# Sending one batch's tokens to their experts by indirect DMA, and gating inside the attention loop

### What does this kernel compute?

```python
# x: 2 x 512 x 256; S = 1024, HEADS = 16, DHEAD = 64, E = 8 experts
def xattn(latents, context):
    lat, ctx = layer_norm(latents), layer_norm(context)      # with gains and biases
    q = heads(lat @ Wq); k, v = split(heads(ctx @ Wkv)); k = apply_rope(k, cos, sin)
    attn = softmax(clip(q @ k.T * DHEAD ** -0.5, -11, 11))
    return merge(attn @ v) @ Wo + bo

def ffn(x):
    logits = xt @ wg; probs = softmax(logits)
    mask = one_hot(argmax(probs), E)
    locations = cumsum(mask, axis=0) - mask                  # rank of a token in its expert
    mask = mask * (locations < C)                            # C = T // E
    gate = sum(probs * mask, axis=-1)
    dispatch = mask[:, :, None] * one_hot(sum(locations * mask, -1), C)[:, None, :]
    exp_in = einsum('tec,th->ech', dispatch, xt)
    exp_out = einsum('ech,efh->ecf', exp_in, W) + b[:, None, :]
    return einsum('tec,ecf->tf', gate[:, None, None] * dispatch, exp_out)

x = x + xattn(_layernorm(x), ctx_1024)
x = x + ffn(_layernorm(x))       # C is 128: T is 1024 here
```

### What does the change do?

The first batch's output projection is done in units 9 to 12, its layer norm in units 13 and 14, and its gating in units 14 and 15. Its normalised tokens are then written by four indirect DMAs into a DRAM table of 128 rows for each expert (rows of the table are zeroed first), the table is loaded, each expert multiplies its own 128 rows alone, the results with bias go to a second table, and four indirect DMAs gather them by token. The second batch is computed as before, through all experts. The ring of exponentials has four slots. Before the loop, the first two chunks' exponentials, clips and sum stand ahead of the second batch's last x rows on ScalarE and VectorE, and the first query and key terms of VectorE stand ahead of four context tiles. The output bias is added to x by an accumulating DMA.

```diff
-        P_SLOTS = 6
+        P_SLOTS = 4
@@ SyncE, in unit 8; then in unit 14; then after the loop
+                if u == PAIRS:
+                    sp.wait_ge(q_done, PAIRS)
+                    for h in range(2):
+                        for k in range(KT):
+                            r = 4 * h + 2 * k
+                            sp.dma_start(late[h][:, k, 0:N].rearrange("p (r n) -> p r n", n=DIM),
+                                         Wo_v[:, r:r + 2, :]).then_inc(wo_loaded, 16)
...
-                    sp.dma_start(wo_sb[:, :, :], Wo_v).then_inc(tail_loaded, 16)
+                    sp.wait_ge(v_done, V_PIECES * GROUPS)
                     sp.dma_start(W_nat[:, :, :], W_v).then_inc(W_loaded, 16)
...
             spread_sums(LAST)
+            sp.wait_ge(rows_sent, 16 * NTB)
+            sp.dma_start(rows[:, :, :], sent_rows[0:SPARE, :].rearrange("(e p) n -> p e n", p=PART)).then_inc(rows_loaded, 16)
+            sp.wait_ge(rows_made, E // 2)
+            sp.dma_start(made_rows.rearrange("(e p) n -> p e n", p=PART), made[:, :, :]).then_inc(rows_stored, 16)
@@ GpSimd, in and after the loop
+                if w == 2:
+                    pool.dma_start(x_sb[:, :, :], bo_b[:, :].unsqueeze(1).broadcast_to([PART, NT, DIM]),
+                                   accum_op=ALU.add).then_inc(bias_added, 16)
...
+            pool.wait_ge(rows_zeroed, 16)
+            pool.wait_ge(slots_made, 1)
+            for t in range(NTB):
+                pool.indirect_dma_start(sent_rows, bass.IndirectOffsetOnAxis(ap=to_slot[:, t:t + 1], axis=0),
+                                        x_1n0[:, t, :], None).then_inc(rows_sent, 16)
+            pool.wait_ge(rows_stored, 16)
+            for t in range(NTB):
+                pool.indirect_dma_start(got[:, t, :], None, made_rows,
+                                        bass.IndirectOffsetOnAxis(ap=from_slot[:, t:t + 1], axis=0)).then_inc(rows_got, 16)
@@ ScalarE, before the loop
             high_k(0, 1)
+            exp_scores(0)
+            exp_scores(1)
+            high_v_weights(1)
             for g in range(CTX_TURNS, TURNS):
                 scale_turned(1, g)
-            high_v_weights(1)
-            exp_scores(0)
-            exp_scores(1)
@@ VectorE, in the loop
-                    if jj == 2 and w < UNITS:
+                    if jj == 2 and w < LAST:
                         rope_terms(w, 1)
...
+                    if jj == 3 and 0 <= u - FIRST_WO < NTB:
+                        add_first(u - FIRST_WO)
+                    if jj == 0 and u == FIRST_WO + NTB:
+                        first_var()
+                    if jj == 2 and u == FIRST_WO + NTB:
+                        normalise_first()
+                    if jj == 3 and w == LAST:
+                        low_k(LAST, 1)
+                    if jj == 1 and u == LAST:
+                        choose(0)
+                    if jj == 3 and u == LAST:
+                        make_gates(0)
+                        choose_slots()
@@ VectorE, after the loop
+            for g in range(4):
+                low_W(g)
             invert_sums(LAST)
...
             norm_heads(LAST)
+            for g in range(4):
+                low_rows(g)
+            for t in range(NTB + 2, NT):
+                add_part(t)
+            x1_stats()
+            for ep in range(2):
+                make_rows(ep)
+            x1_normalise()
+            for ep in range(2, E // 2):
+                make_rows(ep)
+            low_x1T()
             choose(1)
+            make_gates(1)
+            weigh_tokens()
             add_experts(NTB)
+            add_experts(NTB + 1)
+            finish_first()
...
@@ TensorE
+            def wo_first(t):
+                pe.wait_ge(wo_loaded, 64)
+                pe.wait_ge(heads_normed, PAIRS)
+                pe.wait_ge(den_copied, FIRST_WO + t)
+                for r in range(PAIRS):
+                    last = nc.tensor.matmul(den_ps[:, 0:DIM], attn_T[:, r, t * PART:(t + 1) * PART], wo_pair(r),
+                                            start=(r == 0), stop=(r == PAIRS - 1))
+                last.then_inc(wo_first_done, 1)
...
+            def turn_sent(g):
+                k, h = divmod(g, 2)
+                pe.wait_ge(rows_loaded, 16)
+                pe.wait_ge(W_low, E)
+                for n in range(4):
+                    last = nc.tensor.transpose(psum[:, g, n * PART:(n + 1) * PART], rows[:, 4 * h + n, k * PART:(k + 1) * PART],
+                                               ident[:, :])
+                last.then_inc(rows_turned, 1)
...
+            def weigh_sent(ep):
+                pe.wait_ge(rows_low, 4)
+                for e in (2 * ep, 2 * ep + 1):
+                    cols = slice(e * CAP, (e + 1) * CAP)
+                    terms = [(a[:, k, cols], w_[:, k, e, :]) for k in range(KT) for a, w_ in
+                             ((rowsT_h, WT_h), (rowsT_h, WT_l), (rowsT_l, WT_h))]
+                    for n, (a, w_) in enumerate(terms):
+                        last = nc.tensor.matmul(psum[:, ep, e % 2 * DIM:(e % 2 + 1) * DIM], a, w_,
+                                                start=(n == 0), stop=(n == len(terms) - 1))
+                last.then_inc(rows_weighed, 1)
@@ TensorE, in the last units, and after the loop
+                    if jj == 2 and 0 <= u - FIRST_WO < NTB:
+                        wo_first(u - FIRST_WO)
+                    if jj == 2 and w == LAST:
+                        turn_first()
+                    if jj == 0 and w == UNITS:
+                        gate_logits(0)
+                    if jj == 2 and w == UNITS:
+                        ranks(0)
...
+            for g in range(4):
                 turn_W(g)
             pe.wait_ge(o_copied, UNITS)
             pe.wait_ge(den_copied, UNITS)
             wo_part(NTB)
             wo_part(NTB + 1)
...
+            for g in range(4, E):
                 turn_W(g)
+            for g in range(4):
+                turn_sent(g)
+            wo_part(NTB + 2)
+            wo_part(NTB + 3)
             wo_last()
+            for ep in range(E // 2):
+                weigh_sent(ep)
+            turn_x1()
+            gate_logits(1)
+            experts(NTB)
+            ranks(1)
+            experts(NTB + 1)
+            turn_weights()
+            experts(NTB + 2)
+            experts_bias()
+            experts(NTB + 3)
```

More of the change, by code:

```diff
@@ L123, in xattn_moe_kernel @@
         rank_w = sb("rank_w", [PART, E])
+        shifted, expd, first, weight = [sb(name, [PART, NT, E]) for name in ("shifted", "expd", "first", "weight")]
+        x_1n0 = sb("x_1n0", [PART, NTB, DIM])
+        zeros = sb("zeros", [PART, DIM])
+        slot0_of = sb("slot0_of", [PART, E])
+        spare_i = sb("spare_i", [PART, NTB], I32)
+        spare = sb("spare", [PART, NTB])
+        keep = sb("keep", [PART, NTB, E])
+        slot_e = sb("slot_e", [PART, NTB, E])
+        kept = sb("kept", [PART, NTB])
+        gate_kept = sb("gate_kept", [PART, NTB])
+        slot = sb("slot", [PART, NTB])
+        slot_any = sb("slot_any", [PART, NTB])
+        to_slot = sb("to_slot", [PART, NTB], I32)
+        from_slot = sb("from_slot", [PART, NTB], I32)
         logit = sb("logit", [PART, NT, E])
@@ L140, in xattn_moe_kernel @@
         WT_l = over("WT_l", [PART, KT, E, DIM], ctx_space + w_bytes, FP32R)
[L141 to L152, removed]
+        W_nat = over("W_nat", [PART, E * KT, DIM], raw_space)
+        late = [over(f"late_{n}", [PART, KT, BATCH * N], x_space + n * 4 * KT * BATCH * N) for n in range(2)]
+        x_1T0 = over("x_1T0", [PART, KT, N], ctx_space)
+        kb = 1024
+        x_1 = over("x_1", [PART, NTB, DIM], k_space)
+        x_1n = over("x_1n", [PART, NTB, DIM], k_space + 4 * kb)
+        x_1T = over("x_1T", [PART, KT, N], k_space + 8 * kb)
+        x_1Th = over("x_1Th", [PART, KT, N], k_space + 12 * kb, FP32R)
+        acc = over("acc", [PART, NT, DIM], k_space + 16 * kb)
+        rows = over("rows", [PART, E, DIM], k_space + 24 * kb)
+        rowsT_h = over("rowsT_h", [PART, KT, E * CAP], k_space + 32 * kb, FP32R)
+        rowsT_l = over("rowsT_l", [PART, KT, E * CAP], k_space + 40 * kb, FP32R)
+        made = over("made", [PART, E, DIM], k_space + 48 * kb)
+        got = over("got", [PART, NTB, DIM], k_space + 56 * kb)
+        x_1Tl = over("x_1Tl", [PART, KT, N], k_space + 60 * kb, FP32R)
+        acc_odd = over("acc_odd", [PART, 2, DIM], rot_space)
+        weight_T = over("weight_T", [E, N], rot_space + 4 * kb)
         psum = es.enter_context(nc.psum_tensor("psum", [PART, 8, BANK], FP32))
@@ L237, in v_bank, with out_half, turned_first, wo_pair @@
             return piece_bank(pieces_before(2 * group - 1 + p // 2) + (1, 4)[p % 2])
+        def out_half(t):
+            return psum[:, 4 + t // 2, (t % 2) * DIM:(t % 2 + 1) * DIM]
+        def turned_first(k):
+            return piece_bank(pieces_before(LAST) + (3, 2)[k])
+        def wo_pair(r):
+            return late[r // 4][:, r % 4 // 2, r % 2 * DIM:(r % 2 + 1) * DIM]
```

(200 more changed lines are left out.)

293 lines of the change are left out of this document (99 added, 194 removed).

### What does the profiler show before the change?

The page is one execution under the profiler, slowest core; times in us unless marked ns, Lnnn a source line. Parts: engine busy times, 40 slices in busy tenths (PEclk is TensorE's granted clock), DMA queues, the critical chain, the costliest instruction groups (busy, mean ns, idle before and its releaser), DMA issues.

```text
span 485.8 us, 7076 instructions
## 1 busy us (share of the span) xinstructions
PE 454.2 (93%) x2540; PEld 291.2 (60%) x2540; DVE 402.7 (83%) x684; ACT 239.6 (49%) x322; POOL 136.5 (28%) x166
## 2 busy tenths in 40 slices
PE   0658999999999999999999999999999999999997
PEld 0647655656565555556565655555554656988875
DVE  5799887889898988887898889888878584777866
ACT  1759554656556555556564565556554343512000
POOL 4535313344351705232322415142323200000000
PEclk9979899999999999999999999999999999999999
DMA  8814115123322514052242316041322900000011
GB/s 198 225 65 45 16 19 97 31 37 57 75 45 23 120 12 66 9 122 43 25 85 48 50 17 130 2 67 17 50 44 23 281 23 23 23 1 0 2 43 43
DMA packets 36273, 28.00 MB, mean 58 GB/s; under 512 B 16744, under 2 KB 30064, under 8 KB 36240
## 3 DMA queue, kind: packets, MB, share of 16 engines
q0 software_dynamic: 6320, 8.53, 15.5%
q1 hardware_dynamic: 29920, 19.03, 13.6%
HBM read 17.98 MB, written 1.11 MB: 39 GB/s over the span
## 4 chain that ended last, share of the span: by engine, by line
PE 77%; DVE 10%; ACT 5%; DMA 4%; issue 3%; POOL 1%; SPq 0%; DVEq 0%; ACTq 0%
PE psum L1000 21%; PE psum L987 18%; PE psum L1131 9%; PE psum L948 8%; PE psum L971 6%; PE psum L929 5%; PE psum L1009 3%; DMA k_rot<-k_sin 3%; PE psum L1043 2%; DVE probs L686 2%; DVE psum_acc L697 2%; ACT psum_acc L390 1%; PE psum L1036 1%; DMA attn_T<-in_ctx_dram 1%; DVE bn L574 1%
## 5 line engine op out<-in xcount | busy, mean ns | idle before, releaser
L350 POOL DMA_DIRECT2D k_rot<-k_sin x128 | 112.5, 1494 | 234.7 <-DVE k_rot L656 234.7
L457 ACT ACTIVATE probs<-psum 128x1024 f32<-128x1024 f32 x128 | 126.0, 1024 | 25.3 <-PE psum L987 25.3
L697 DVE TENSOR_TENSOR psum_acc<-psum_acc,probs 128x1024 f32<-128x1024 f32 x96 | 117.4, 1223 | 2.2
L1000 PE MATMUL psum<-probs,v_sb 128*64 128x512 f32 x512 | 116.9, 598 | 0.0
L686 DVE TENSOR_SCALAR probs<-probs 128x1024 f32<-128x1024 f32 x128 | 89.1, 706 | 31.2 <-ACT probs L457 31.2
L1000 PEld LDWEIGHTS psum<-probs,v_sb 128*64 128x64 f32 x512 | 33.9, 136 | 66.3 <-issue 60.3
L987 PE MATMUL psum<-q_hi,k_hi 64*128 64x512 f32 x256 | 57.5, 446 | 4.5 <-ACT probs L457 3.4
L987 PE MATMUL psum<-q_hi,k_lo 64*128 64x512 f32 x256 | 50.9, 393 | 0.0
L987 PE MATMUL psum<-q_lo,k_hi 64*128 64x512 f32 x256 | 50.8, 393 | 0.0
L987 PEld LDWEIGHTS psum<-q_hi,k_hi 64*128 64x128 f32 x256 | 24.0, 184 | 41.5 <-issue 30.3
L971 PE MATMUL psum<-wv_h,ctxT_h 128*128 128x256 f32 x128 | 36.5, 285 | 0.0
(11 more groups left out here) (136 smaller groups left out, 731.2 us busy)
## 6 DMA issues: line engine op xcount, KB each, us to landing
k_rot<-k_sin POOLq DMA_DIRECT2D x128, 64.0 KB, 3.5
rden_b<-rden_scratch SPq DMA_DIRECT2D x32, 128.0 KB, 3.1
attn_T<-in_ctx_dram SPq DMA_DIRECT2D x4, 512.0 KB, 6.9
wqk_raw<-in_L_xattn_Wq_dram SPq DMA_DIRECT2D x8, 256.0 KB, 3.3
wqk_raw<-in_L_xattn_Wkv_dram SPq DMA_DIRECT2D x8, 256.0 KB, 4.2
wv_raw<-in_L_xattn_Wkv_dram SPq DMA_DIRECT2D x8, 256.0 KB, 4.4
W_nat<-in_L_ffn_W_dram SPq DMA_DIRECT2D x1, 2048.0 KB, 12.2
x_sb<-in_x_dram SPq DMA_DIRECT2D x2, 512.0 KB, 4.9
```

The lines of the kernel that those rows point to most:

```text
L350: pool.dma_start(k_rot[to, half, :], k_sin[of, half, :], accum_op=ALU.add).then_inc(k_swapped[half], 16)
L457: nc.scalar.activation(probs[:, c % P_SLOTS, :, :], scores[c % 2], ACT.Exp, scale=SCALE).then_inc(exp_done, 1)
L697: nc.vector.tensor_tensor(psum_acc[:, u % 2, :], prev, chunk(c), ALU.add).then_inc(summed, 1)
L1000: last = nc.tensor.matmul(o_ps[head_rows(h), :], v_sb[:, u // 2 % 2, j, at + h * DHEAD:at + (h + 1) * DHEAD], probs[:, c % P_SLOTS, h, :], ...
```

### How fast was the old version?

| | before |
|---|---|
| time, median of 3 runs (lowest, highest) | 488.19 us (487.78, 490.36) |
| profiled execution: its time | 487.64 us |
| profiled execution: span of the trace | 485.8 us |
| TensorE matmuls busy | 454.2 us, 93% |
| VectorE busy | 402.7 us, 83% |
| ScalarE busy | 239.6 us, 49% |
| GpSimd busy | 136.5 us, 28% |

### What happened to the run time?

Run time went up by 0.52%.

| | before | after |
|---|---|---|
| time, median of 11 runs each (lowest, highest) | 488.19 us (487.52, 490.36) | 491.17 us (488.76, 493.16) |
| ratio after to before, 95% interval | | 1.0052 (1.0031 to 1.0074) |
| profiled execution: time, span | 487.64, 485.8 us | 492.68, 490.6 us |
| TensorE matmuls busy | 454.2 us, 93% | 445.6 us, 91% |
| VectorE busy | 402.7 us, 83% | 390.5 us, 80% |

The account below looks back on a forecast made before the run. The prediction took TensorE to bound both the loop and the tail. It summed -16.5 (work saved) + 8 (wait) - 2 (start) + 2 (slots and gating) to about -8.5 us, so 479.5 us, between 471 and 489.

Parts of the forecast that it names:

- The saved TensorE work: First batch's experts: 21.9 us and 1.92 us of bias matmuls removed, 5.5 and about 1.8 us added; net about 16.5 us.
- TensorE bounds both stretches, so moved work costs the same: Loop and tail: TensorE sets the pace, so first-batch work moved from tail into loop costs the same; only removed work pays.
- One wait of 8 us, for the rows: After the last chunk's clipping: TensorE has about 8 us of work to fill 16 us of sends and loading; 8 us charged.
- The round trip: Sending the first batch's rows to the table, say 9 us, and loading 1 MB back, say 7 us.
- Four slots and gating in the loop, 2 us: In the loop: four probability slots in place of six, with some 10 us of VectorE gating work, cost about 2 us.
- The way to a loss that the prediction named: In the loop: VectorE can't hold the pace with four slots; 17 us lost, about 494.5 us; chance of slower 0.17.
- The first exponentials, 2 us: At the start: exponentials ahead of the second batch's x rows give about 2 us.

### Why was the prediction wrong?

The prediction was 479.5 us (471 to 489), the time 491.17 us against 488.19 us before: it forecast the wrong direction. (Its terms add up to -8.5 us, which from 488.19 us is 479.7 us.)

**The main cause.** The change takes about 17 us of work from TensorE but leaves it without work in places where it had been full, and TensorE is no longer what sets the end there. The last unit, which lost 7.2 us of output projection, still took 12.99 us (13.14 before): TensorE waited 3.9 us for VectorE's choice of experts. The tail, from the last unit's sums to the end, with some 19.6 us less for TensorE to do, 2.8 of it moved into the loop, became only 5.9 us shorter: 7.5 us of waits on its chain, and 6.2 us by which matmuls in it ran longer, most of that at half the granted clock. Filling the gaps with idle transposes, which removes no wait, brought the time to 486.8 us; loading the expert weights behind the attention sums as well brought it to 483.8 us, 0.9% faster than before. So the falls of the clock behind the gaps, and the wait that those loads caused, are what turned the change into a loss. What keeps it another 4.3 us from the forecast no run took apart: in the trace of that kernel TensorE still waits 3.0 us (1.0 for the heads, 0.9 for the partial sums, 0.6 for the rows, 0.5 for the weighing), and its idle transposes stand where it waited before.

**The saved TensorE work: right.** The forecast counted 16.5 us net for sending tokens to one expert each in place of all eight. From the chains: experts and biases of four tiles, 22.2 + 1.9 us, and the turned weights, 0.4 us, went; the sent rows' transposes took 1.97 us and their 48 matmuls 5.75 us. That is 16.8 us.

**"TensorE bounds both stretches, so moved work costs the same": this step failed.** It was true of the loop, where the four moved projections cost 3.5 to 3.6 us a unit, as in the kernel before. It was not true of the stretches that the work left. In the last unit VectorE has the clips and sums of eight chunks, and now the choice of experts between them; TensorE was busy for 9.38 of 13.30 us. In its midst VectorE stood still for 3.2 us, for a transfer of sums: the 4 KB store ahead of it took 7.61 us because 2 MB of expert weights and 1 MB of biases had been issued just before it on the same queue. With the loads behind, it took 1.4 us and the last unit 7.95 us. The Trainium skill says in "DMA: Bandwidth & Descriptors", section "Queues, rings and completion order", that on each DMA engine the descriptors of a ring are consumed in ring order. The two landing times agree. In the kernel before, such a store took 8.7 us behind the load of the expert weights, but it lay under 7.2 us of projection, and TensorE waited 0.3 us. That VectorE and not TensorE sets the pace here is shown by the idle transposes: they alone brought the last unit to 9.92 us, yet the rows of the table for the first batch's tokens were known only 0.3 us earlier.

**One wait of 8 us, for the rows: mis-sized, and others were missing.** The round trip itself was forecast well: 16 us for sending and loading, and 14.4 us from the ready slots, each token's row in the table (418.44 us), to the rows' first transpose (432.88 us). But TensorE waited only 2.7 us there, and with other rows read early, so that nothing waited for the sends, the median was 1.7 us lower, with intervals that overlap, and the kernel still slower than before. The loss was spread over small waits that the forecast did not price: 3.9 us for the ranks, 1.6 and 1.5 us for the weighing on VectorE, 0.9 us for the second batch's partial sums and 0.8 us ahead of its gate logits. Before, the second batch's normalisation ran beside experts of the first, and TensorE's waits from 385 us on were 0.3 us in all. That fewer tiles of experts leave too little to lay over these waits is the likely reason; no run tested it.

**The clock: not in the sum at all.** The kernel before showed 1.00 from 405 us on, and the forecast took its matmul durations for the new tail. The same 24 matmuls took 5.5 us at full clock and 7.91 and 7.33 us in the two tiles that began at about 0.50. Keeping TensorE busy with idle transposes gave 4.2 us back between the rows and the end, by the traces; with the expert-weight loads issued behind the store, where the falls came at other places, it gave 2.8 us. The Trainium skill, "TensorE: Matmul & The Clock Gate", section "What's actually happening", puts the rate down to how busy the engine has been recently. The kernel with idle transposes agrees: its clock was 1.00 from 425 to 478 us.

**Four slots and gating in the loop, 2 us: nothing.** A unit takes 22.07 us in both traces while nothing is added to it, with TensorE busy for 49.92 of 50.00 us with four slots. The way to a loss that the prediction named, TensorE waiting for VectorE all through the loop, did not come: its waits from 60 to 385 us were 1.9 us, against 2.6 us before.

**The first exponentials, 2 us: open.** With the old order ahead of the loop put back the median was 2.1 us higher, with intervals that overlap; by the traces the new order gives 0.5 us. It is not the cause of the loss either way.

### What carries over to other kernels?

Before taking work from the engine that sets the pace, look at each place it leaves and ask what the other engines need there; the saving ends where the next wait begins. When TensorE's work shrinks, price the waits that appear, and the matmuls behind them at half the clock as well. Put a small transfer that an engine stands on ahead of bulk loads on the same queue, above all once the work that hid it is gone.

### What did the runs show that was not expected?

Waits of similar length left the clock in different states: after 2.7 us without a matmul (430.2 to 432.9 us) it was still 1.00, while behind a 1.5 us wait it was at 0.52 from 479.8 to 482 us and at 1.00 again from 484 us on. The same wait of 1.6 us ahead of the second batch's second tile was followed by 5.72 us for its matmuls in the changed kernel and by 7.35 us in the kernel whose expert-weight loads stood behind the store. So a wait's length alone did not tell what the clock did behind it. Work that nobody reads, placed in front of waits, made the changed kernel 4.4 us faster. And slow matmuls need not cost: the weighing of the last four chunks took 6.28 us in place of 3.65 us, and with it back at speed the rows came no earlier.
